# Two graph layers on one core: W loaded in halves earlier in the weight stream, and VectorE operands moved to PSUM

## The chip, the cores and the metric

The kernel runs on 1 core of one Trainium2 chip. The metric is device time in microseconds (us) of one execution, as the median of several runs. Engines are named as in the profile: PE (TensorE matmul, PEld its weight loads), DVE (VectorE), ACT (ScalarE), POOL (GpSimd), SP (SyncE, here only issuing DMAs).

## The reference, cut to what matters

All is float32; x is 96 x 1024 (nodes by features), and there are 3168 edges.

```python
# layer 0: graph attention with 16 heads of 64
q = x @ wq.T + bq;  k = x @ wk.T + bk;  v = x @ wv.T + bv
q2 = (q @ wiq.T + biq);  k2 = (k @ wik.T + bik);  v2 = (v @ wiv.T + biv)   # split in heads
mask = full((N, N), -inf); mask[src, dst] = softplus(edge_type_weights)[edge_type - 1]  # + diagonal
scores = einsum('hnd,hmd->hnm', q2, k2) * scale + mask[None]
out = einsum('hnm,hmd->hnd', softmax(scores), v2)
x = layernorm(x + out @ wo.T + bo)
# layer 1: graph attention with one head
h = x @ W
al = h @ a[:d];  ar = h @ a[d:]
e = exp(-leaky_relu(al[src] + ar[dst], 0.1))
rowsum = segment_sum(e, src);  h_prime = segment_sum(e[:, None] * h[dst], src) / (rowsum + EPS)
x = layernorm(x + elu(h_prime))
```

## The kernel before

**The stream.** The seven 1024 x 1024 matrices of layer 0 are read in 28 tiles of 256 rows, 1 MB each: tiles 0 to 3 are wq, 4 to 7 wk, 8 to 11 wiq, 12 to 15 wik, 16 to 19 wv, 20 to 23 wiv, 24 to 27 wo. A tile lands in one of six places of `raw`, DVE transposes it in two instructions into one of six places of `wt` (`transpose_tile`), and PE multiplies it. A tile's load may be issued once DVE has transposed the tile six before it. Each tile is loaded in four bands of 32 partitions, two issued by SP and two by ACT. SP issues its loads in order, with nothing between them. ACT issues its bands between its other work; `LOADS_AT` says behind which tile's evacuation. W of layer 1 (`gat_w`, 4 MB) stays in SBUF as `w_cols` and is loaded in four quarters of 256 columns, one behind each of the tiles in `GAT_W_AFTER`.

**What each engine does, in its own fixed order.** All order is written by hand; engines meet only by semaphores.

- PE: `column_products` for tiles 0 to 19, with the edges' small products between them (`spread_keys` at tiles 4 to 7, the count of edges at `EDGES_AT`, the scores behind tile 16); `row_products` for tiles 20 to 23, which make v2; `transpose_probs`, `mix_heads` (probabilities times v2, into oT) and `project` (oT times wo). Then the graph layer.
- ACT: `evacuate` brings each column product out of PSUM. It also does the softmax's `exps`, `evacuate_probsT`, `evacuate_v2` and `add_up`, which sums one of POOL's products along its row.
- DVE: the transposes; `compare_keys` (which edge of equal keys is the last); `read_edges`, `build_mask` and `read_count`; `mask_scores` and `scale_probs` for each of four banks of scores; `evacuate_oT`; `products_with_a`; `residual_1`; the layer norms.
- POOL: the constants, the small loads, edge encodings (`dst_val` is the last), then W times a. For eight chunks k of W and two halves (sides) of a there are 16 row sums; POOL multiplies 14 of them (`POOL_TURNS`), each 128 x 1024, into three rooms in turn, and ACT sums them. A product can start only when the sum three turns before it is done, since it takes over its room. Then `wsum`, the sum of the first columns of W over k, and at last a power for each layer norm's variance.

In the kernel before, POOL waits for the whole of W (`gat_w_in`, four semaphores) ahead of its first product. `gat_a_all`, a spread over columns, is made by DVE behind tiles 13 and 14. In `scale_probs` and in `build_mask` both operands of the two-input instructions are in SBUF.

The names in the profile are those of the storage: `gat_w_sb` is W, `wa_prod` and `scratch` are the rooms of POOL's products, `qT` is oT at the end, `vT` the layer's output, `late` holds probsT and v2.

Of the kernel before, what the change touches and what calls it, by code (L numbers as in the profile page):

```python
# [30 lines left out]
def build(nc, x, src, dst, edge_type_5, etw, wq, bq, wk, bk, wv, bv, wiq, biq, wik, bik, wiv, biv, wo, bo,  # L31
# [62 lines left out]
    with ctx:  # L94
# [224 lines left out]
        def load_gat_w(queue, g, bands):  # L319

            gw = gat_w.rearrange("(a k b) n -> a b k n", a=4, k=KC)
            cols = slice(TR * g, TR * g + TR)
            for a in bands:
                queue.dma_start(w_cols[32 * a:32 * a + 32, :, cols], gw[a, :, :, cols]).then_inc(gat_w_in[g], 16)

        def load(queue, tile, bands):

            load_bands(queue, tile, bands)
            if tile in GAT_W_AFTER:
                load_gat_w(queue, GAT_W_AFTER.index(tile), bands)  # L330
# [801 lines left out]
```

## Time and profile before

| | |
|---|---|
| median of 3 runs | 146.72 us (145.52 to 147.69) |
| profiled execution, its own time | 146.31 us |
| its span | 144.6 us |
| PE busy | 126.1 us (87%) |
| DVE busy | 108.5 us (75%) |
| POOL busy | 77.4 us (54%) |
| ACT busy | 54.1 us (37%) |
| read from HBM | 34.06 MB |

1.7 us of the profiled time lie outside its span. The profile shows one execution; times within it are counted from the start of the span. A matmul of float32 stands as two records. A busy PE is not PE at its peak. The granted clock of PE was 0.996 of full speed over the span.

### The profile page before, as it was taken

How to read it: one execution, taken by the hardware profiler on the slowest of the kernel's cores; microseconds unless marked ns; L12 is line 12 of the kernel's file. 1: busy time of each engine (PE TensorE's matmuls, PEld its weight loads, DVE VectorE, ACT ScalarE, POOL GpSimd, SP SyncE). 2: the span in 40 equal slices, each digit the busy share in tenths (PEclk: the TensorE clock that was granted, in tenths of full speed). 3: DMA queues.
4: the chain of work that ended last, by engine and by line, in shares of the span. 5: the costliest groups of instructions: out<-in, count | busy, mean ns of one | idle time of the engine just before them, and what ended most of it. 6: DMA issues, size and time to landing. Idle time of an engine off the chain costs nothing.

```text
span 144.6 us, 3919 instructions
## 1 busy us (share of the span) xinstructions
PE 126.1 (87%) x1598; PEld 112.6 (78%) x1598; DVE 108.5 (75%) x207; ACT 54.1 (37%) x158; POOL 77.4 (54%) x76
## 2 busy tenths in 40 slices
PE   5978869999995999999998789959979999999920
PEld 5867759898885999999998778736769998977810
DVE  0266378579999999888174999999999955855462
ACT  3111202446863510221113458961976330163210
POOL 6998479999400840000009995692399999300010
PEclk9999999999999999999999999999999999999998
DMA  4999999999999999999999999999930000000003
GB/s 119 255 261 267 318 346 345 346 346 344 347 345 348 347 344 348 344 347 345 345 347 346 349 351 350 317 348 347 232 83 7 5 0 5 0 0 0 0 0 109
DMA packets 36306, 34.71 MB, mean 240 GB/s; under 512 B 3112, under 2 KB 36080, under 8 KB 36288
## 3 DMA queue, kind: packets, MB, share of 16 engines
q1 hardware_dynamic: 18144, 17.57, 40.7%
q10 hardware_dynamic: 17600, 16.78, 38.6%
q8 instruction: 12, 0.20, 0.6%
q0 software_dynamic: 544, 0.12, 0.6%
q14 instruction: 6, 0.05, 0.1%
HBM read 34.06 MB, written 0.39 MB: 238 GB/s over the span
## 4 chain that ended last, share of the span: by engine, by line
DMA 35%; DVE 27%; issue 20%; PE 11%; SPq 4%; POOLq 0%; POOL 0%; DVEq 0%; ACT 0%
DVE wt L631 18%; DMA raw<-in_L_gnn_wk 9%; DMA raw<-in_L_gnn_wv 9%; DMA raw<-in_L_gnn_wiv 8%; PE misc L999 8%; DMA raw<-in_L_gnn_wq 6%; DVE scratch L642 4%; DMA x_nodes<-in_x 3%; SPq L301 2%; SPq L305 2%; PE acc L1038 1%; PE misc L861 1%; DVE small L696 1%; DVE probs L684 1%; PE wide L1078 1%
## 5 line engine op out<-in xcount | busy, mean ns | idle before, releaser
L631 DVE STREAM_TRANSPOSE wt<-raw 128x1024 f32<-128x1024 f32 x56 | 66.2, 1220 | 17.2 <-DMA raw<-in_L_gnn_wq 7.1
L899 PE MATMUL acc<-xT,wt 128*64 128x96 f32 (+1 forms) x576 | 40.6, 258 | 5.3 <-DVE wt L631 3.9
L899 PEld LDWEIGHTS acc<-xT,wt 128*64 128x64 f32 (+1 forms) x576 | 38.1, 155 | 8.1 <-DVE wt L631 3.2
L442 POOL TENSOR_TENSOR wa_prod<-gat_w_sb,gat_a_all 128x1024 f32<-128x1024 f32 x10 | 23.2, 2342 | 30.7 <-DMA gat_w_sb<-in_L_gnn_W 24.0
L913 PE MATMUL wide<-wt,vT 128*96 128x256 f32 x64 | 14.7, 383 | 2.0 <-DVE wt L631 2.0
L899 PE MATMUL acc<-qT,wt 128*64 128x96 f32 (+1 forms) x192 | 13.2, 257 | 1.8 <-DVE wt L631 1.8
L913 PEld LDWEIGHTS wide<-wt,vT 128*96 128x96 f32 x64 | 10.1, 163 | 5.8 <-DVE wt L631 2.6
L899 PEld LDWEIGHTS acc<-qT,wt 128*64 128x64 f32 (+1 forms) x192 | 12.7, 155 | 2.3 <-issue 2.1
L509 ACT ACTIVATE wa_prod<-wa_prod 128x1024 f32<-128x1024 f32 x10 | 10.5, 1053 | 8.6 <-POOL wa_prod L442 8.5
L899 PE MATMUL acc<-kT,wt 128*64 128x96 f32 (+1 forms) x192 | 13.1, 257 | 0.0
L899 PEld LDWEIGHTS acc<-kT,wt 128*64 128x64 f32 (+1 forms) x192 | 12.7, 155 | 0.2
L999 PE MATMUL misc<-qT,wt 128*64 128x96 f32 x256 | 11.0, 247 | 1.0 <-DVE qT L736 1.0
L999 PEld LDWEIGHTS misc<-qT,wt 128*64 128x64 f32 x256 | 10.6, 137 | 1.3 <-DVE qT L736 1.2
L515 ACT ACTIVATE apart<-node_ids,edge_cols 128x96 f32<-128x96 f32 x25 | 7.2, 363 | 8.6 <-DVE wt L631 6.6
L454 POOL TENSOR_TENSOR small<-small 96x1 f32<-96x1 f32 x2 | 1.1, 566 | 16.1 <-DVE small L700 16.1
L442 POOL TENSOR_TENSOR scratch<-gat_w_sb,gat_a_all 128x1024 f32<-128x1024 f32 x4 | 8.8, 2194 | 1.1 <-ACT scratch L509 1.1
L642 DVE SCALAR_TENSOR_TENSOR scratch<-misc,edge_cols,later 128x128 f32<-128x128 f32 x25 | 7.0, 346 | 0.0
L500 ACT ACTIVATE probs<-probs,small 96x96 f32<-96x96 f32 x16 | 5.8, 360 | 1.7 <-issue 1.3
L426 POOL TENSOR_SCALAR probs<-probs 128x2400 bf16<-128x2400 bf16 x1 | 6.3, 6298 | 0.1
L491 ACT ACTIVATE qT<-acc,biasT 128x96 f32<-128x96 f32 x8 | 2.3, 336 | 9.7 <-PE acc L899 9.7
L1038 PE MATMUL acc<-gat_w_sb,vT 128*96 128x256 f32 (+1 forms) x32 | 5.9, 330 | 0.0
L446 POOL TENSOR_TENSOR wsum<-wsum,gat_w_sb 128x384 f32<-128x384 f32 x6 | 5.6, 930 | 0.5
(171 smaller groups left out, 169.2 us busy)
## 6 DMA issues: line engine op xcount, KB each, us to landing
raw<-in_L_gnn_wq SPq DMA_DIRECT2D x17, 128.0 KB, 8.2
raw<-in_L_gnn_wiq SPq DMA_DIRECT2D x8, 256.0 KB, 11.3
raw<-in_L_gnn_wiq ACTq DMA_DIRECT2D x8, 256.0 KB, 11.3
raw<-in_L_gnn_wik SPq DMA_DIRECT2D x8, 256.0 KB, 10.9
raw<-in_L_gnn_wik ACTq DMA_DIRECT2D x8, 256.0 KB, 11.2
gat_w_sb<-in_L_gnn_W ACTq DMA_DIRECT2D x8, 256.0 KB, 11.8
gat_w_sb<-in_L_gnn_W SPq DMA_DIRECT2D x8, 256.0 KB, 12.4
raw<-in_L_gnn_wv ACTq DMA_DIRECT2D x8, 256.0 KB, 12.0
```

The source lines that it names most:

```text
L426: nc.gpsimd.tensor_scalar(src_hot, src_hot, 0.0, None, ALU.is_equal).then_inc(src_hot_ready, 1)
L442: nc.gpsimd.tensor_tensor(products[turn % 3], w_cols[:, k, :], gat_a_all[:, side, :], ALU.mult).then_inc(wa_prod_ready, 1)
L446: ins = nc.gpsimd.tensor_tensor(wsum[:, :], wsum[:, :], w_cols[:, k, 0:3 * P], ALU.add)
L500: nc.scalar.activation(probs[:, hh, :], probs[:, hh, :], ACT.Exp, bias=col(NMAX + 4 * b + slot_of(hh)), accum_out=col(ROWSUM + 4 * b + slo ...
L509: nc.scalar.activation(products[turn % 3], products[turn % 3], ACT.Copy, accum_out=wa[:, k, side:side + 1]).then_inc(wa_ready, 1)
L515: last = nc.scalar.activation(apart[:, j, :], node_ids[:, :], ACT.Square, scale=-1.0, bias=edge_cols[:, 1, DG * g + j:DG * g + j + 1])
L631: nc.vector.transpose(o, i).then_inc(wt_ready, 1)
L642: last = nc.vector.scalar_tensor_tensor(out=junk[0:EP, at + j * EP:at + (j + 1) * EP], in0=misc[g % 4][0:EP, j * EP:(j + 1) * EP], scalar= ...
L899: last = nc.tensor.matmul(acc[turn % 2][c:c + cols, j * N:(j + 1) * N], wt[:, slot, at:at + cols], rhs[:, k, :], start=(k == 0), stop=(k = ...
L913: last = nc.tensor.matmul(wide[t // 2][0:N, (t % 2) * TR:(t % 2 + 1) * TR], vT[:, k, :], wt[:, slot, k * TR:(k + 1) * TR], start=(i == 0), ...
L999: last = nc.tensor.matmul(misc[2 + t // 2][c:c + PROJECT_COLS, i * N:(i + 1) * N], wt[:, tile % NWT, at:at + PROJECT_COLS], oT[:, k, :], s ...
L1038: last = nc.tensor.matmul(acc[part][0:N, 0:cols.stop - cols.start], yT[:, k, :], gat_w_sb[:, k, cols], start=(k == 0), stop=(k == KC - 1))
```

## The change

Five edits, all in the order of work or the place of operands. No arithmetic changes.

1. W is loaded in four pieces by halves of k and halves of the columns (512 columns wide instead of 256), each a unit of the stream of its own. The two pieces of the first half of k stand behind tiles 12 and 13, those of the second half behind tiles 21 and 22. `LOADS_AT` names units. ACT issues tiles 20, 21, 25, 26 and 27 at other places.
2. POOL multiplies eight turns (chunks 0 to 3, both sides) once the first half of W is in, then adds the first four chunks for `wsum`, and does the other six turns and four additions behind the second half. ACT's sums follow by `SUMS_AT`.
3. `build_mask` keeps `part` and `term` in PSUM (bank wide1) and stands behind tile 17; `scale_probs` writes its reciprocals to PSUM. Masks are made at tiles 18 to 21. `evacuate_oT` stands behind tiles 24 and 26.
4. `compare_keys` is spread over tiles 6 to 11.
5. The loads of a and of the edge type weights come behind the edges' on POOL; PE transposes a behind tile 7 instead of 2. DVE spreads it behind tiles 12 and 13. X_ROWS and SP_MORE shift a few rows and one band between the queues of SP and ACT.

```diff
-    GAT_W_AFTER = (14, 15, 16, 17)
+    W_UNITS = tuple(range(TILES, TILES + 4))
+    UNITS = (*range(13), W_UNITS[0], 13, W_UNITS[1], *range(14, 22), W_UNITS[2], 22, W_UNITS[3], *range(23, TILES))
...
+    KEYS_AT = {6: (0, 1), 7: (2,), 8: (3,), 9: (4,), 10: (5,), 11: (6,)}
+    GAT_A_AT = 7
     ETW_AT = 9
+    SPREAD_AT = (12, 13)
     EDGES_AT = 12
+    SUMS_AT = {13: (0, 1), 14: (2,), 15: (3, 4), 16: (5,), 17: (6, 7)}
...
-    MASK_AT = (17, 18, 20, 21)
+    MASK_AT = (18, 19, 20, 21)
...
-    X_ROWS = 64
-    SP_MORE = {(2, 0): 2}
+    X_ROWS = 56
+    SP_MORE = {(3, 1): 2}
-    LOADS_AT = {0: (5,), 1: (6,), 2: (7,), 3: (8, 9), 4: (10, 11), 5: (12,), 6: (13,), 7: (14,), 9: (15,), 10: (16,),
-                12: (17,), 13: (18,), 14: (19,), 15: (20,), 16: (21,), 17: (22,), 18: (23,), 19: (24,)}
+    LOADS_AT = {0: (5,), 1: (6,), 2: (7,), 3: (8, 9), 4: (10,), 5: (11,), 6: (12,), 7: (W_UNITS[0], 13),
+                8: (W_UNITS[1],), 9: (14,), 10: (15,), 11: (16,), 12: (17,), 13: (18,), 14: (19, 20), 15: (21,),
+                16: (W_UNITS[2],), 17: (22, W_UNITS[3]), 18: (23,), 19: (24,)}
...
         def load_gat_w(queue, g, bands):
             gw = gat_w.rearrange("(a k b) n -> a b k n", a=4, k=KC)
-            cols = slice(TR * g, TR * g + TR)
+            ks = slice(KC // 2 * (g // 2), KC // 2 * (g // 2) + KC // 2)
+            cols = slice(HALF * (g % 2), HALF * (g % 2) + HALF)
...
@@ gpsimd
-            for g in range(4):
+            for g in range(2):
                 pool.wait_ge(gat_w_in[g], 64)
+            products(range(0, KC))
             link(nc.gpsimd.tensor_tensor(wsum[:, :], w_cols[:, 0, 0:3 * P], w_cols[:, 1, 0:3 * P], ALU.add))
+            for k in range(2, KC // 2):
+                link(nc.gpsimd.tensor_tensor(wsum[:, :], wsum[:, :], w_cols[:, k, 0:3 * P], ALU.add))
+            for g in range(2, 4):
+                pool.wait_ge(gat_w_in[g], 64)
+            products(range(KC, POOL_TURNS))
+            for k in range(KC // 2, KC):
...
@@ scalar
             exps(2)
             load(act, T_WO + 1, ODD_BANDS)
-            add_up((3,))
             exps(1)
-            add_up((4,))
+            load(act, T_WO + 2, ODD_BANDS)
             exps(3)
-            load(act, T_WO + 2, ODD_BANDS)
-            add_up((5,))
+            load(act, T_WO + 3, ODD_BANDS)
+            evacuate_v2(0)
+            add_up((8, 9, 10))
             evacuate_probsT((0, 2))
-            evacuate_v2(0)
-            load(act, T_WO + 3, ODD_BANDS)
-            add_up((6, 7, 8))
+            add_up((11, 12))
+            evacuate_v2(1)
             evacuate_probsT((1, 3))
-            add_up((9,))
-            evacuate_v2(1)
-            add_up(range(10, POOL_TURNS))
+            add_up((13,))
...
@@ vector, build_mask
+                part, term = wide[1][0:N, N:2 * N], wide[1][0:N, 2 * N:3 * N]
...
+                    link(nc.vector.tensor_scalar(term, part, float(w), etw_soft[:, w:w + 1], ALU.is_equal, ALU.mult))
+                    ins = nc.vector.tensor_tensor(mask[:, :], mask[:, :], term, ALU.add)
...
@@ vector, scale_probs
-                link(nc.vector.reciprocal(col(ROWINV + 4 * b, 4), col(ROWSUM + 4 * b, 4)))
+                inverse = misc[b][0:N, 4 * N:4 * N + 4]
+                link(nc.vector.reciprocal(inverse, col(ROWSUM + 4 * b, 4)))
```

On ACT the place is between the exponentials of the last bank and the graph layer. L526 and L545 are `evacuate_probsT`, L532 and L551 `evacuate_v2`, L509 and L528 `add_up`. Before:

```order
75 L305 DMA raw<-in_L0_gnn_wo 32x8x256 x2
76 L509 ACTIVATE scratch,gat_w_sb<-scratch 128x1024
77 L526 ACTIVATE late<-misc0 96x384
78 L526 ACTIVATE late<-misc2 96x384
79 L532 ACTIVATE late<-wide0 96x512
80 L305 DMA raw<-in_L0_gnn_wo 32x8x256 x2
81 L509 ACTIVATE wa_prod,gat_w_sb<-wa_prod 128x1024 x2
82 L509 ACTIVATE scratch,gat_w_sb<-scratch 128x1024
83 L526 ACTIVATE late<-misc1 96x384
84 L526 ACTIVATE late<-misc3 96x384
```

In the changed kernel, at the same place:

```order
77 L311 DMA raw<-in_L0_gnn_wo 32x8x256 x2
78 L551 ACTIVATE late<-wide0 96x512
79 L528 ACTIVATE scratch,gat_w_sb<-scratch 128x1024
80 L528 ACTIVATE wa_prod,gat_w_sb<-wa_prod 128x1024 x2
81 L545 ACTIVATE late<-misc0 96x384
82 L545 ACTIVATE late<-misc2 96x384
83 L528 ACTIVATE scratch,gat_w_sb<-scratch 128x1024
84 L528 ACTIVATE wa_prod,gat_w_sb<-wa_prod 128x1024
85 L551 ACTIVATE late<-wide1 96x512
86 L545 ACTIVATE late<-misc1 96x384
87 L545 ACTIVATE late<-misc3 96x384
```

The last load has moved ahead of the evacuations; three sums (turns 8, 9, 10) now stand ahead of the first pair of them and two more (11, 12) ahead of the second.

On POOL the place is behind `dst_val` (L441). L452 are the products in the changed kernel, L458, L460 and L465 the additions for `wsum`:

```order
55 L441 TENSOR_TENSOR late<-late,edge_work 128x25x96
56 L452 TENSOR_TENSOR wa_prod<-gat_w_sb,gat_a_all 128x1024 x2
57 L452 TENSOR_TENSOR scratch<-gat_w_sb,gat_a_all 128x1024
58 L452 TENSOR_TENSOR wa_prod<-gat_w_sb,gat_a_all 128x1024 x2
59 L452 TENSOR_TENSOR scratch<-gat_w_sb,gat_a_all 128x1024
60 L452 TENSOR_TENSOR wa_prod<-gat_w_sb,gat_a_all 128x1024 x2
61 L458 TENSOR_TENSOR wsum<-gat_w_sb 128x384
62 L460 TENSOR_TENSOR wsum<-wsum,gat_w_sb 128x384 x2
63 L452 TENSOR_TENSOR scratch<-gat_w_sb,gat_a_all 128x1024
64 L452 TENSOR_TENSOR wa_prod<-gat_w_sb,gat_a_all 128x1024 x2
65 L452 TENSOR_TENSOR scratch<-gat_w_sb,gat_a_all 128x1024
66 L452 TENSOR_TENSOR wa_prod<-gat_w_sb,gat_a_all 128x1024 x2
```

Before, the 14 products stood in one row, with all of `wsum` behind them. Now half of `wsum` stands behind the eighth product, and the wait for the second half of W is between it and the ninth.

On DVE the place is around tile 24, with L646 the transposes (two for a tile), L747 and L750 the scaling and L756 `evacuate_oT`:

```order
56 L747 RECIPROCAL misc1<-small 96x4
57 L750 TENSOR_TENSOR probs<-probs,misc1 96x4x96
58 L747 RECIPROCAL misc3<-small 96x4
59 L750 TENSOR_TENSOR probs<-probs,misc3 96x4x96
60 L646 STREAM_TRANSPOSE wt<-raw 128x4x8x32 x2
61 L756 TENSOR_TENSOR qT<-acc0,biasT 128x384
62 L646 STREAM_TRANSPOSE wt<-raw 128x4x8x32 x4
63 L756 TENSOR_TENSOR qT<-acc1,biasT 128x384
```

Before, four transposes (tiles 24 and 25) stood ahead of the first evacuation, and four (26 and 27) between it and the second; now the second stands ahead of tile 27.

## Rows read from the trace of the kernel before

**Rows 1.** The page's 40 equal slices: DMA busy tenths and GB/s.
```profile
DMA  4999999999999999999999999999930000000003
GB/s 119 255 261 267 318 346 345 346 346 344 347 345 348 347 344 348 344 347 345 345 347 346 349 351 350 317 348 347 232 83 7 5 0 5 0 0 0 0 0 109
```
**Rows 2.** The chain of waits around `project`: start us, us, what.
```profile
106.95 0.46 DVE qT L736
...
107.45 1.54 PE misc L999 x32
...
109.79 9.39 PE misc L999 x224
119.18 1.90 PE acc L1038 x8
```
**Rows 3.** DVE's timeline, tiles 15 and 18: start, us, what, idle before.
```profile
60.65 2.37 DVE L631 STREAM_TRANSPOSE wt<-raw 128x1024 f32<-128x1024 f32 x2 [0.46 <-DMA raw<-in_L_gnn_wik]
...
79.08 2.37 DVE L631 STREAM_TRANSPOSE wt<-raw 128x1024 f32<-128x1024 f32 x2 [2.08 <-DMA raw<-in_L_gnn_wv]
```
**Rows 4.** DVE's timeline from 81 us: masks, transposes, scalings, oT, a product.
```profile
81.37 0.71 DVE L684 SCALAR_TENSOR_TENSOR probs<-misc,mask 96x96 f32<-96x96 f32 x4
...
82.58 4.83 DVE L631 STREAM_TRANSPOSE wt<-raw 128x1024 f32<-128x1024 f32 x4
...
92.25 1.97 DVE L730 TENSOR_TENSOR probs<-probs,small 96x384 f32<-96x384 f32 x1
...
96.59 2.22 DVE L730 TENSOR_TENSOR probs<-probs,small 96x384 f32<-96x384 f32 x1
...
101.86 0.55 DVE L730 TENSOR_TENSOR probs<-probs,small 96x384 f32<-96x384 f32 x1
...
106.88 0.52 DVE L736 TENSOR_TENSOR qT<-acc,biasT 128x384 f32<-128x384 f32 x1
...
113.54 3.27 DVE L720 SCALAR_TENSOR_TENSOR raw<-gat_w_sb,gat_a_all 128x1024 f32<-128x1024 f32 x1
```
**Rows 5.** POOL's timeline: `dst_val`, products with a (L442), `wsum` (L446).
```profile
47.94 4.21 POOL L432 TENSOR_TENSOR late<-late,edge_work 128x2400 bf16<-128x2400 bf16 x1 [0.60 <-ACT late L518]
76.19 3.95 POOL L442 TENSOR_TENSOR wa_prod<-gat_w_sb,gat_a_all 128x1024 f32<-128x1024 f32 x2 [24.04 <-DMA gat_w_sb<-in_L_gnn_W]
...
91.44 5.00 POOL L442 TENSOR_TENSOR wa_prod<-gat_w_sb,gat_a_all 128x1024 f32<-128x1024 f32 x2 [1.59 <-ACT wa_prod L509]
...
103.36 4.32 POOL L442 TENSOR_TENSOR wa_prod<-gat_w_sb,gat_a_all 128x1024 f32<-128x1024 f32 x2 [4.96 <-ACT wa_prod L509]
...
117.61 5.97 POOL L446 TENSOR_TENSOR wsum<-wsum,gat_w_sb 128x384 f32<-128x384 f32 x6
```
**Rows 6.** DVE's timeline: the mask's first and last step, the count's read.
```profile
64.15 0.27 DVE L665 TENSOR_SCALAR weight_term<-mask_part,etw_soft 96x96 f32<-96x96 f32 x1
...
66.22 0.26 DVE L667 TENSOR_TENSOR mask<-mask,weight_term 96x96 f32<-96x96 f32 x1
...
75.38 0.22 DVE L676 TENSOR_SCALAR absentT<-wide 96x96 f32<-96x96 f32 x1
```
**Rows 7.** PE's timeline: tiles 9 to 11, tiles 20 and 21, transposes of probs.
```profile
45.35 10.31 PE L899 MATMUL acc<-qT,wt 128*128 128x96 f32 x128 [1.57 <-DVE wt L631]
...
87.67 7.12 PE L913 MATMUL wide<-wt,vT 128*96 128x256 f32 x32
...
100.09 0.83 PE L1011 MATMUL misc<-ident,probs 96*96 96x96 f32 x8
```
**Rows 8.** ACT's timeline: a sum, v2, two evacuations of probsT.
```profile
95.17 1.04 ACT L509 ACTIVATE scratch<-scratch 128x1024 f32<-128x1024 f32 x1
96.12 0.19 ACT L509 ACTIVATION_READ_ACCUMULATOR scratch<-scratch 128x1 f32 x1
...
101.38 0.59 ACT L532 ACTIVATE late<-wide 96x512 f32<-96x512 f32 x1
...
106.18 0.86 ACT L526 ACTIVATE late<-misc 96x384 f32<-96x384 f32 x2 [0.82 <-PE misc L1011]
```

More of the change, by code:

```diff
@@ L321, in load_gat_w, with load @@
             gw = gat_w.rearrange("(a k b) n -> a b k n", a=4, k=KC)
-            cols = slice(TR * g, TR * g + TR)
+            ks = slice(KC // 2 * (g // 2), KC // 2 * (g // 2) + KC // 2)
+            cols = slice(HALF * (g % 2), HALF * (g % 2) + HALF)
             for a in bands:
[L324 to L330, printed above, removed]
+                queue.dma_start(w_cols[32 * a:32 * a + 32, ks, cols], gw[a, :, ks, cols]).then_inc(gat_w_in[g], 16)
+        def load(queue, unit, bands):
+            if unit < TILES:
+                load_bands(queue, unit, bands)
+            else:
+                load_gat_w(queue, unit - TILES, bands)
         block = ctx.enter_context(nc.Block())
@@ L339, in _ @@
                     load_half(sp, tile, j, half_bands(tile, j)[0])
-            for tile in range(HALVED_LOADS, TILES):
-                load(sp, tile, EVEN_BANDS)
+            for unit in UNITS[HALVED_LOADS:]:
+                load(sp, unit, EVEN_BANDS)
             for half in range(2):
@@ L508, in add_up @@
                     act.wait_ge(wa_prod_ready, turn + 1)
-                    nc.scalar.activation(products[turn % 3], products[turn % 3], ACT.Copy,
+                    nc.scalar.activation(rooms[turn % 3], rooms[turn % 3], ACT.Copy,
                                          accum_out=wa[:, k, side:side + 1]).then_inc(wa_ready, 1)
@@ L540, in _ @@
                         "p (k c) -> p k c", k=4), ACT.Copy).then_inc(edge_cols_ready, 1)
-                    nc.scalar.activation(gat_a_cols[:, :], misc[3][:, P:P + NA], ACT.Copy
-                                         ).then_inc(gat_a_cols_ready, 1)
-                for later_tile in LOADS_AT.get(tile, ()):
-                    load(act, later_tile, ODD_BANDS)
+                if tile == GAT_A_AT:
+                    act.wait_ge(gat_a_psum, 1)
+                    nc.scalar.activation(gat_a_cols[:, :], wide[1][:, 0:NA], ACT.Copy).then_inc(gat_a_cols_ready, 1)
+                for unit in LOADS_AT.get(tile, ()):
+                    load(act, unit, ODD_BANDS)
                 if tile == 3:
@@ L549, in _ @@
                     place_dst(g)
-                if tile == 12:
+                if tile == 10:
                     act.wait_ge(etw_pre, 1)
@@ L758, in _ @@
                     dve.wait_ge(xT_ready, 2)
-                if tile in (13, 14):
-                    side = tile - 13
+                if tile in SPREAD_AT:
+                    side = SPREAD_AT.index(tile)
                     dve.wait_ge(gat_a_cols_ready, 1)
@@ L768, in _ @@
                     dve.wait_ge(pool_const, 1)
[L769 to L772 removed]
+                for g in KEYS_AT.get(tile, ()):
+                    compare_keys(g)
+                if tile == EDGES_AT + 1:
+                    soften_weights()
+                if tile == EDGES_AT + 2:
                     read_edges()
[L774 removed]
                 if tile == EDGES_AT + 5:
                     read_count()
[L777 removed]
+                    build_mask()
+                if tile == MASK_AT[0]:
                     dve.wait_ge(mask_ready, 1)
@@ L782, in _ @@
                     scale_probs(b)
-                if tile == 25:
+                if tile == 24:
                     evacuate_oT(0)
-            evacuate_oT(1)
+                if tile == 26:
+                    evacuate_oT(1)
             products_with_a((6, 7))
@@ L944, in _ @@
                         spread_keys(g)
+                if tile == GAT_A_AT:
+                    pe.wait_ge(gat_a_in, 16)
+                    nc.tensor.transpose(wide[1][:, 0:NA], wa_prod[0:NA, 1, F - P:F], ident[0:NA, 0:NA]
+                                        ).then_inc(gat_a_psum, 1)
                 if tile == EDGES_AT:
```

62 lines of the change are left out of this document (26 added, 36 removed).

## The prediction, made before the changed kernel ran

> **What bounds the kernel now.** I began with the page. Its slices show the DMA engines full from 15 us to about 101 us at 344 to 351 GB/s, with one dip to 317, and then running out [rows 1]. The first two thirds are therefore a stream of 32 megabyte units (28 weight tiles, 4 of W), and what can be won there is order, not bytes. The chain of waits then names the end: DVE's evacuation of qT (oT of the first half) at 106.95, the 256 matmul records of `project` without a gap from 107.45 to 119.1, and behind them the graph layer [rows 2]. From 119.18 to the end, 25.4 us, the chain holds nothing that this change edits, so **the question is when `project` starts**. Its own work is 119.11 - 107.45 = 11.7 us with `mix_heads(1)` inside.
>
> Why 107.45? DVE's timeline shows two different stages. Tiles 15, 16, 17 and 18 are each waited for, from 60.65 to 79.08 [rows 3]: there W lies between the tiles and DVE is starved. They are the 17th, 19th, 21st and 23rd units of the stream, so a unit takes (79.08 - 60.65) / 6 = 3.07 us. From 79.08 on the tiles come every 3.07 us, but DVE needs 2.38 for a tile (four transposes in 4.8), 1.2 for a bank of masked scores and 0.65 to 2.4 for a bank's scaling, and it has next to no idle time until `project` runs. Two scalings took 1.97 and 2.22 us beside a product of POOL, one without it 0.55 [rows 4]. So DVE is behind at the end because it starved earlier. POOL shows the same twice over: it sat 24 us until W was in, at 76.19 [rows 5].
>
> **Part 1, W in halves.** By halves of k, the first half of W follows tiles 12 and 13 (units 14 and 16) and the second follows 21 and 22 (units 25 and 27). With 3.07 us a unit, tile 14 comes at 60.65, where tile 15 came before; tiles 17 to 21 at 69.9, 72.9, 76, 79.1 and 82.2, which is 3 to 6 us sooner; tile 22 at 88.3; the last of W at 79.08 + 4 x 3.07 = 91.4; tiles 23 to 27 at 94.4, 97.5, 100.6, 103.6, 106.7 as in the order before. W's packets double in length. If nothing else changes that gives nothing; one unit every 3.07 us is what the whole steady stage shows, and I keep it. The Trainium skill (DMA: Bandwidth & Descriptors, Specifications) puts HBM at about 358 GB/s for a core, above the 347 here; if only the four W units ran at that pace, W would end some 0.4 us sooner, an estimate from that page. No row here shows packets of that length in the steady stage.
>
> **Part 2, DVE replayed from tile 17.** Transpose 69.9 to 72.3. The read of the count costs 0.3, from 75.38 to 75.69 before [rows 6]. The mask now stands here: eight linked steps, 64.15 to 66.5 before or 0.295 each [rows 6], with the cast some 2.7, to 75.3. Then, at 2.38 and 1.2: tile 18 and its bank to 78.9, tile 19 to 82.5, 20 to 86.1, 21 to 89.7. A scaling to 90.35, tile 22 to 92.7, a scaling to 93.4. Tile 23 waits for its data: 94.4 to 96.8. Two scalings to 98.1, tile 24 to 100.5.
>
> This takes a scaling at 0.65 with POOL at work. The nearest rows: L736, a tensor_tensor with one operand in PSUM, took 0.52 beside a product of POOL; the scalings with both in SBUF took 1.97 and 2.22, and L720 3.27 [rows 4]. The change makes one operand of the scalings and of the mask's four additions PSUM, which is L736's kind, so I take 0.55, with 2.2 as the other end (a rival, below). The mask's steps I leave at 0.295. A rule on the other side stands in the Trainium skill (VectorE: DVE Perf Modes, Why PSUM operands drop a tier): a one-source fp32 operation loses its double pace with any operand in PSUM. On 96 columns that would be about 0.05 us for each of four terms, an estimate of 0.2 us in all; the one-source read of PSUM at 75.38 took 0.22 [rows 6], so the trace shows no such loss at this size.
>
> Spreading the key comparisons moves no work off DVE; it evens it. Before, tiles 7, 8 and 9 each stood behind eight comparisons, and PE waited 1.57 us for tile 9 at 45.35 [rows 7]. That wait goes. The last comparison moves behind two more tiles, 2 x 2.38 = 4.8 us, and POOL's `dst_val` with it, from 47.94 + 4.21 = 52.2 [rows 5] to about 57; PE, which asks for it behind tile 12, gets there at 45.35 + 10.31 + 2.9 - 1.6 = 57.0 [rows 7]. I cost it at nothing: PE has slack there, because the ends below hang on W. The cover is thin, and a miss moves PE's whole middle, but `project` only once it passes some 1.5 us, since in this replay PE waits for DVE again at tiles 20 and 22 and for ACT behind them. The two small loads leave POOL's list ahead of the edges and PE's transpose of `a` goes from tile 2 to 7; the stream's bytes are the same either way, so I take zero. X_ROWS and SP_MORE only shift rows between two queues.
>
> **Part 3, POOL and ACT.** POOL's first eight products now run from about 58.5, with DVE's spread of `a` behind tile 13, and end by about 76, well ahead. Turns 8 to 12 start at 91.4, when the second half of W is in. A product takes 2.16 (4.32 for two with DVE only transposing), with 1.98 and 2.50 as the ends [rows 5]: turn 10 ends at 97.9, turn 12 at 102.2. ACT now stands in order behind these. Its sum over a product takes 1.04 + 0.19 less an overlap, 1.15 [rows 8]. `add_up((8, 9, 10))` ends at 99.1 and only then `evacuate_probsT((0, 2))` goes, to 100.0. PE is ready for it sooner: tile 22 is multiplied by 92.7 + 3.6 = 96.3, transposes 0.8 to 97.1 [rows 7]. So ACT's wait for POOL is a **new wait on the path**. Then `mix_heads(0)` to 100.8, oT at 101.3 (before 107.4). PE does the second part of tile 23 and the transposes to 103.5. ACT takes turn 12 at 102.2 to 103.35, then v2 0.5 and two evacuations 0.86 [rows 8]: 104.8. There `project` starts, against 107.45: **2.65 us sooner**. Tile 27 waits for `evacuate_oT(1)` (107.6) and is ready at 110.0, while PE would want it at 109.8: 0.2 back. `project` ends at 104.8 + 11.7 + 0.2 = 116.7 against 119.1.
>
> Who is queued behind ACT's new waits: load 27 no longer, since it stands ahead of them (before, it was issued at 101 and the stream ran thin [rows 1]). Behind: only evacuations already counted. DVE waits at `evacuate_oT(0)` ahead of tile 25 till 100.8, later than the tile's arrival by 0.2 to 0.7, absorbed by tile 26's arrival. Turn 13 and the rest of wsum (4 x 1.0 [rows 5]) end by 108.4, where before wsum ended at 123.6, so POOL's power for the variance stays free.
>
> **Sum.** 2.4 us less. On the profiled execution's own 146.3 that is 143.9; against the median of 146.7 it is 144.3. I forecast 144.1.
>
> **Rivals.**
> (a) *The new wait is not there.* If products go at 1.98 and W comes somewhat early, turn 12 ends at 101 and PE itself sets the start: the transposes end at about 103, evacuation 0.9, `project` at 103.9, end 115.8. Gain 3.3, up to 4 if the stream's last tiles come earlier as well: 142.6 to 143.4. For it: the first pair took 3.95 [rows 5]. Against it: pairs beside transposes at 2.16.
> (b) *POOL slower.* A pair took 5.00 at 91.44 [rows 5]. Five at 2.5 end at 103.9, `project` starts at 106.5 and ends at 118.2 or so: gain 0.9 to 1.2, 145.5. Against: that pair stood beside the very scalings that move to PSUM.
> (c) *No effect*: W's place in the stream is only exchanged, and ACT, with its sums ahead of PE's evacuations at tiles 13 to 17, holds up PE as much as DVE did: 146.5. Against: a sum takes 1.15 us, one or two of them stand between evacuations that are 10.31 / 3 = 3.4 us apart [rows 7], and POOL has the products done by then.
> (d) *Slower: the operands in PSUM don't free the port.* Then the mask's additions stand beside turns 6 and 7 of POOL (up to 4.3 us lost) and four scalings beside turns 8 to 11 (1.4 to 1.65 each, as 1.97 and 2.22 against 0.55). DVE has 1 us of slack in all, at tile 23. Tile 24 ends near 107.3, tile 27 near 115.5, and PE needs five parts of 9.39 / 7 = 1.34 after it [rows 2], 6.8 with its wait: 122.3, 3.2 later than now, 149.9. It decides from the point where tile 27 ends later than 112.4, 2.4 us beyond my replay. Against it L736's two rows of 0.515. The Trainium skill (SBUF — State Buffer, Who interferes with whom) says that only VectorE operations with two SBUF inputs or in a two-port mode take the shared pair, and L736 agrees with 0.52 us.
>
> **Chances.** Forecast 0.45 (143.5 to 145.0), (a) 0.25, (b) 0.17, (c) 0.06, (d) 0.07. Two per cent of 146.7 is 2.9 us, about what a measurement can tell from no change; the border is at 143.8, so (a) and a quarter of the forecast's own spread are faster: 0.36. Slower 0.07, the rest within. The range 142.7 to 146.2 leaves out (d), most of (c), and the far end of (a).
>
> **What would show it.** Right: POOL's first product near 58, its ninth near 91.4; scalings at 0.55 beside it; no gap of DVE over 1 us between tiles 17 and 21; ACT's evacuations of probsT at about 99 and 104, each right behind a sum; `project` from about 104.8; 25.4 us behind it unchanged. Wrong: PE waits of over 1 us at tiles 12 to 14 (comparisons too late), scalings over 1.5 us, products at 2.5, a stream that is below 344 GB/s anywhere between 18 and 103 us, or another length of the tail.

## The result, and the profile after

The changed kernel takes **145.5 us** (median of 20 runs, 144.73 to 146.15), the kernel before 147.56 (20 runs, 145.52 to 148.63). The ratio is 0.990 (95% interval 0.988 to 0.992): about 1.0% or 1.5 us faster, where 2.4 us were forecast. It compares fast executions alone, without those of the kernel before that are over 1.5% above its fastest, and so is not the quotient of the two medians. The span of its profiled execution is 143.7 us.

The end first. The chain of waits of the changed kernel, start, us, what:

```profile
80.57 12.38 DMA gat_w_sb<-in_L_gnn_W
...
93.17 2.00 POOL scratch L452
95.17 4.29 POOL wa_prod L452 x2
...
99.48 1.15 ACT wa_prod L528 x2
100.63 0.76 ACT late L545 x2
...
101.43 0.87 PE acc L1007 x32
102.30 1.90 PE wide L933 x8
104.20 0.66 PE misc L1036 x8
...
106.25 1.54 PE misc L1024 x32
...
111.55 6.82 PE misc L1024 x160
118.37 1.90 PE acc L1063 x8
```

Read it upwards. `project` (L1024) starts at 106.25, where it stood at 107.45 [rows 2]. Ahead of it the chain goes as the replay had it: mixing, evacuation of probsT, ACT's sums, POOL's products, the last of W. Only W is late, by 1.8 us: 93.17 against the 91.4 of the replay. The graph layer begins at 118.3; from there to the end it is 25.4 us, as before.

The cause is in the slices (DMA busy tenths, GB/s):

```profile
DMA  2899999999999999999999999999940000000003
GB/s 111 241 298 326 338 291 345 329 346 349 349 347 337 317 316 320 338 351 347 347 349 346 326 315 327 324 347 351 347 159 7 5 0 5 0 0 0 0 0 109
```

The DMA engines are as full as in [rows 1], but move less: 316 to 320 GB/s in slices 14 to 16 and 315 to 327 in slices 23 to 26, exactly the two stretches in which W flows. By stages (start:end, us, busy us of PE, PEld, DVE, ACT and POOL with their counts, clock, DMA share, GB/s):

```profile
43.00:58.00 15.00, 14.90 (x216) 14.43 (x215) 13.41 (x29) 4.48 (x16) 4.74 (x3) 1.00 1.09 322
58.00:79.00 21.00, 19.83 (x286) 19.04 (x284) 16.75 (x30) 9.30 (x22) 18.22 (x10) 1.00 1.10 347
79.00:93.00 14.00, 12.84 (x112) 10.57 (x108) 13.83 (x28) 8.34 (x35) 1.68 (x2) 1.00 1.09 322
```

25 GB/s less over 15 + 14 us is 725 KB, or 2.1 us of a stream of 347 GB/s. This is one execution; experiment 3 shows how far others with the same loads of W differ from it. Half is lost by the first pair of pieces: tile 17 is transposed from 70.98, where the replay had 69.9.

DVE's timeline, the counterparts of [rows 4] and [rows 6]: the mask's first pair of steps, a scaling, tile 23, a scaling, `evacuate_oT(0)`:

```profile
73.86 0.32 DVE L685 TENSOR_SCALAR wide<-wide,etw_soft 96x96 f32<-96x96 f32 x1
74.21 0.25 DVE L686 TENSOR_TENSOR mask<-mask,wide 96x96 f32<-96x96 f32 x1
...
93.44 0.55 DVE L750 TENSOR_TENSOR probs<-probs,misc 96x384 f32<-96x384 f32 x1
96.06 2.37 DVE L646 STREAM_TRANSPOSE wt<-raw 128x1024 f32<-128x1024 f32 x2 [2.06 <-DMA raw<-in_L_gnn_wiv]
...
98.53 0.55 DVE L750 TENSOR_TENSOR probs<-probs,misc 96x384 f32<-96x384 f32 x1
...
102.37 0.56 DVE L756 TENSOR_TENSOR qT<-acc,biasT 128x384 f32<-128x384 f32 x1
```

All four scalings take 0.55 us beside POOL (1.97 and 2.22 in [rows 4]). DVE is no longer behind: it waits 2.06 us for tile 23. POOL's and ACT's timelines, the counterparts of [rows 5] and [rows 8]:

```profile
59.46 3.95 POOL L452 TENSOR_TENSOR wa_prod<-gat_w_sb,gat_a_all 128x1024 f32<-128x1024 f32 x2 [3.59 <-DVE gat_a_all L782]
...
93.17 2.00 POOL L452 TENSOR_TENSOR scratch<-gat_w_sb,gat_a_all 128x1024 f32<-128x1024 f32 x1 [12.41 <-DMA gat_w_sb<-in_L_gnn_W]
95.13 4.32 POOL L452 TENSOR_TENSOR wa_prod<-gat_w_sb,gat_a_all 128x1024 f32<-128x1024 f32 x2
```
```profile
99.48 1.06 ACT L528 ACTIVATE wa_prod<-wa_prod 128x1024 f32<-128x1024 f32 x1 [1.16 <-POOL wa_prod L452]
...
100.53 0.84 ACT L545 ACTIVATE late<-misc 96x384 f32<-96x384 f32 x2
```

The new wait is there: ACT stands 1.16 us for POOL's eleventh product, with PE's evacuation behind it. PE's timeline answers [rows 7]:

```profile
40.17 13.28 PE L919 MATMUL acc<-qT,wt 128*64 128x96 f32 x192
```

Tiles 8 to 11 run without the gap of 1.57 us.

### The profile page after: what moved, and what is told of

Its sections match the earlier page's. It is cut to its first block, busy times and chain, and to the rows that moved or that the text cites. A ratio compares the mean times of both kernels' runs of the same rounds, so it can differ in the third digit from the quotient of the medians.

```text
span 143.7 us, 3921 instructions
## 1 busy us (share of the span) xinstructions
PE 126.5 (88%) x1598; PEld 112.6 (78%) x1598; DVE 104.6 (73%) x207; ACT 54.1 (38%) x158; POOL 74.7 (52%) x76
## 4 chain that ended last, share of the span: by engine, by line
PE 34%; DMA 33%; issue 13%; DVE 6%; POOL 5%; ACT 3%; ACTq 3%; POOLq 0%; DVEq 0%
PE acc L919 22%; DMA raw<-in_L_gnn_wik 10%; DMA raw<-in_L_gnn_wk 9%; DMA gat_w_sb<-in_L_gnn_W 9%; PE misc L1024 6%; DMA raw<-in_L_gnn_wq 5%; DVE wt L646 4%; POOL wa_prod L452 3%; ACTq L322 2%; POOL scratch L452 1%; PE acc L1063 1%; PE wide L933 1%; PE acc L1007 1%; PE misc L991 1%; DVE small L715 1%
## 5 line engine op out<-in xcount | busy, mean ns | idle before, releaser
L646 DVE STREAM_TRANSPOSE wt<-raw 128x1024 f32<-128x1024 f32 x56 | 66.9, 1225 | 18.1 <-DMA raw<-in_L_gnn_wq 6.5
L452 POOL TENSOR_TENSOR wa_prod<-gat_w_sb,gat_a_all 128x1024 f32<-128x1024 f32 x10 | 21.6, 2185 | 4.8 <-DVE gat_a_all L782 3.6
L452 POOL TENSOR_TENSOR scratch<-gat_w_sb,gat_a_all 128x1024 f32<-128x1024 f32 x4 | 8.8, 2192 | 12.4 <-DMA gat_w_sb<-in_L_gnn_W 12.4
L528 ACT ACTIVATE wa_prod<-wa_prod 128x1024 f32<-128x1024 f32 x10 | 10.5, 1054 | 6.4 <-issue 2.8
L1024 PE MATMUL misc<-qT,wt 128*64 128x96 f32 x256 | 11.2, 247 | 1.6 <-issue 1.4
L1024 PEld LDWEIGHTS misc<-qT,wt 128*64 128x64 f32 x256 | 10.7, 137 | 2.1 <-issue 1.6
```

The costliest lines, as they stand in the source:

```text
L452: nc.gpsimd.tensor_tensor(rooms[turn % 3], w_cols[:, k, :], gat_a_all[:, side, :], ALU.mult).then_inc(wa_prod_ready, 1)
L528: nc.scalar.activation(rooms[turn % 3], rooms[turn % 3], ACT.Copy, accum_out=wa[:, k, side:side + 1]).then_inc(wa_ready, 1)
L646: nc.vector.transpose(o, i).then_inc(wt_ready, 1)
L1024: last = nc.tensor.matmul(misc[2 + t // 2][c:c + PROJECT_COLS, i * N:(i + 1) * N], wt[:, tile % NWT, at:at + PROJECT_COLS], oT[:, k, :], s ...
```

## The experiments

The kernel before was run beside each kernel, on the same chip, with medians of 146.94 to 147.41. Each ratio is to it. Stages and starts of instructions are from the one profiled execution of each kernel.

**1. W in packets of 1 KB: `w_1k`.** Each of W's pieces as two loads of 256 columns. A packet is one unbroken run of a row, so 256 columns of float32 make packets of 1 KB, and the 512 columns of the changed kernel 2 KB.

```diff
-                queue.dma_start(w_cols[32 * a:32 * a + 32, ks, cols], gw[a, :, ks, cols]).then_inc(gat_w_in[g], 16)
+                for half in (slice(cols.start, cols.start + TR), slice(cols.start + TR, cols.stop)):
+                    queue.dma_start(w_cols[32 * a:32 * a + 32, ks, half], gw[a, :, ks, half]).then_inc(gat_w_in[g], 16)
...
```

The engines' waits for W count to 128 instead of 64 with it.

> The changed kernel with each piece of W loaded by two DMAs of 256 columns (1 KB packets) instead of one of 512 (2 KB); place and bytes are the same. Theory P (packets): the 2 KB packets are why the stream ran at 322 GB/s from 43 to 58 us and from 79 to 93 us of the changed kernel's trace, against 347 around them, 2.1 us in all. Then those stretches go back to about 346, POOL's ninth product starts near 91.2 instead of 93.2, tile 23 near 94.2 instead of 96.1, project near 104.7 instead of 106.2, and the time falls by 1.2 to 1.8 us against the changed kernel (143.9 to 144.3 where that is 145.5). Rival Q (place): W between the tiles at those places, or the order of issues on the two queues, makes the dips; then they stay, and the time is that of the changed kernel within 0.4 us.

143.68 us, ratio 0.977 (0.972 to 0.981). Its stages, with the columns as above:

```profile
43.00:58.00 15.00, 14.89 (x218) 14.31 (x214) 14.36 (x30) 5.32 (x18) 4.75 (x3) 1.00 1.10 347
58.00:79.00 21.00, 20.71 (x307) 20.05 (x306) 16.75 (x31) 9.20 (x22) 19.03 (x11) 1.00 1.10 346
79.00:93.00 14.00, 12.43 (x95) 10.06 (x91) 13.83 (x28) 9.15 (x40) 2.57 (x2) 1.00 1.10 348
```

And its PE at the end:

```profile
104.45 1.54 PE L1025 MATMUL misc<-qT,wt 128*64 128x96 f32 x32 [1.39 <-issue]
...
116.50 1.97 PE L1064 MATMUL acc<-gat_w_sb,vT 128*96 128x256 f32 x8
```

POOL's ninth product starts at 91.36 (replay: 91.4), `project` at 104.45 (104.8) and it ends at 116.50 (116.7). With the stream at its old pace these steps of the replay hold to 0.4 us. `w_1k` is faster than both kernels, and no other version was faster.

**2. Packets of 4 KB: `w_4k`.** Pieces of two k and all 1024 columns.

> The changed kernel with W's pieces as two chunks of k by all 1024 columns: 4 KB packets, bytes and places the same. If a longer packet costs the stream more: the two stretches (43 to 58, 79 to 93 us) fall below the changed kernel's 322 GB/s, to 300 or so, and the time rises by 1 to 2 us above 145.5. If it is 2 KB alone, or the mixture of lengths: 320 GB/s or more, time within 0.6 us of 145.5.

148.9 us, ratio 1.010 (1.004 to 1.015). The stages:

```profile
43.00:58.00 15.00, 14.89 (x219) 14.31 (x214) 11.54 (x28) 4.66 (x16) 4.74 (x3) 1.00 1.08 295
58.00:79.00 21.00, 18.81 (x265) 18.08 (x263) 17.54 (x28) 8.86 (x20) 17.05 (x8) 1.00 1.10 341
79.00:93.00 14.00, 12.79 (x128) 11.02 (x127) 13.21 (x29) 7.59 (x31) 2.87 (x4) 1.00 1.08 297
```

At one size of load, 256 KB, 2 KB packets give 322 GB/s in the changed kernel (up to 342 in others, experiment 3) and 4 KB packets 295 to 297, with the DMA engines as busy. `project` starts at 109.59, and the kernel is some 3 us slower than the changed one, where 1 to 2 were expected.

**3. The number of loads apart from the length: `w_2k_two_dmas`.** `w_1k` had changed both, so here each piece is two loads of 128 KB with packets of 2 KB. The edit is shown against `w_1k`.

```diff
-                for half in (slice(cols.start, cols.start + TR), slice(cols.start + TR, cols.stop)):
-                    queue.dma_start(w_cols[32 * a:32 * a + 32, ks, half], gw[a, :, ks, half]).then_inc(gat_w_in[g], 16)
+                for two in (slice(ks.start, ks.start + 2), slice(ks.start + 2, ks.stop)):
+                    queue.dma_start(w_cols[32 * a:32 * a + 32, two, cols], gw[a, :, two, cols]).then_inc(gat_w_in[g], 16)
```

> The changed kernel with each of W's pieces issued as two DMAs of 128 KB, as in the fast kernel with 1 KB packets, but split by k (two k and 512 columns each), so that the packets stay 2 KB long. The kernel with 1 KB packets changed two things, the length of the packets and the number of DMAs; this keeps the number alone. Theory (length of the packets): the stream stays at about 322 GB/s where W flows, project at 105.8 to 106.6, 145.2 to 146. Rival (smaller DMAs let the two queues share the engines more evenly): 343 GB/s or more, project at 104.3 to 104.8, 143.5 to 144.

144.74 us, ratio 0.983 (0.974 to 0.991), `project` at 105.44.

```profile
43.00:58.00 15.00, 14.89 (x220) 14.31 (x217) 13.60 (x30) 5.30 (x18) 4.74 (x3) 1.00 1.09 337
...
79.00:93.00 14.00, 12.45 (x102) 10.13 (x98) 13.86 (x27) 8.66 (x38) 1.90 (x3) 1.00 1.09 335
```

By this trace alone 13 to 15 of the 25 GB/s come back with smaller loads. But other kernels below load W exactly as the changed one does, in 256 KB with 2 KB packets at the same places. Here `act_order` (experiment 7), both stretches, and then the first stretch of `operands_sbuf` (experiment 5), which comes before its edit can act:

```profile
43.00:58.00 15.00, 14.90 (x219) 14.31 (x215) 13.13 (x29) 4.66 (x17) 4.74 (x3) 1.00 1.09 340
...
79.00:93.00 14.00, 12.68 (x108) 10.37 (x104) 13.83 (x27) 8.41 (x36) 2.22 (x3) 1.00 1.09 334
```
```profile
43.00:58.00 15.00, 14.90 (x218) 14.32 (x215) 12.72 (x29) 4.63 (x16) 4.74 (x3) 1.00 1.09 342
```

`keys_old` (experiment 9) has 329 and 332. (The second stretch of `operands_sbuf`, 302, is no witness: its DVE is late there and frees the tiles' places late.) So 2 KB packets in 256 KB give 322 to 342 GB/s, from one trace to another, and the 337 and 335 of smaller loads lie inside that: no effect of the number of loads is shown. The length is what separates the kernels. The four with 1 KB packets have 345 to 348 in both stretches, all with 2 KB at most 342, `w_4k` 295 to 297. Large loads with 1 KB packets are no hindrance either: most tiles around W are loaded that way, in bands of 256 KB, at 347. Why traces with the same loads differ by 20 GB/s was not found, so the 2.1 us above are the loss of one execution; in the medians `w_1k` gains 1.8 us.

**4. The same pieces in the old places: `before_w_2k`.** The kernel before, W in pieces of half of k by 512 columns.

> The kernel before with only the shape of W's four pieces changed: half of k by 512 columns (2 KB packets), at the old places behind tiles 14 to 17. Theory P: the stream falls to about 300 GB/s while W flows (55 to 76 us by the trace of before), W is in about 2 us later (POOL's first product near 78 instead of 76.2), tile 18 near 81 instead of 79.1, and the end moves by 1 to 2 us: slower by 0.7 to 1.4 per cent. Rival Q: no change in the stream, the time of before within 0.4 us.

147.85 us, ratio 1.006 (1.002 to 1.010); POOL's first product at 77.14 (76.19 in [rows 5]), `project` at 108.59 (107.45). From 54 to 76 us the stream moves 340 GB/s against 346. The result lies between the two theories: the same packets cost here too, but 6 GB/s and not some 45. That 340 lies within the 322 to 342 of the new places, so whether the loss depends on the place is open.

**5. Operands back in SBUF: `operands_sbuf`.** The changed kernel with `mask_part`, `weight_term` and the reciprocals in SBUF as before.

```diff
-                part, term = wide[1][0:N, N:2 * N], wide[1][0:N, 2 * N:3 * N]
+                part, term = mask_part[:, :], weight_term[:, :]
...
-                inverse = misc[b][0:N, 4 * N:4 * N + 4]
+                inverse = small[0:N, 48 + 4 * b:48 + 4 * b + 4]
```

> The changed kernel with the mask's part and term and the scalings' reciprocals back in SBUF; nothing else. If operands in PSUM are what keeps VectorE clear of GpSimd's products: the scalings beside products go from 0.55 to about 2 us and the mask's additions from 0.25 to between 1 and 2 us where turns 6 and 7 run, VectorE is 3 to 8 us later at tile 22, and the kernel is slower than the changed one by 2 to 6 us. If they do not matter here: same time within 0.4 us.

149.95 us, ratio 1.020 (1.015 to 1.025), `project` at 110.84. DVE's mask in that kernel:

```profile
73.76 2.03 DVE L685 CAST mask_part<-latest_i 96x96 f32<-96x96 int32 x1
75.82 2.27 DVE L687 TENSOR_SCALAR weight_term<-mask_part,etw_soft 96x96 f32<-96x96 f32 x1
78.13 0.84 DVE L688 TENSOR_TENSOR mask<-mask,weight_term 96x96 f32<-96x96 f32 x1
...
81.90 0.26 DVE L688 TENSOR_TENSOR mask<-mask,weight_term 96x96 f32<-96x96 f32 x1
```

The mask ends at 82.1 instead of 76.3, and the four scalings take 1.97, 0.56, 1.24 and 2.15 us instead of 0.55 each. DVE is on the chain of waits from there to tile 27. Without the operands in PSUM the change loses. Instructions with one source lose as well as those with two: the cast took 2.03 and the first term 2.27 beside a product. In the changed kernel, also beside a product, the cast took 0.24 with only its output in PSUM, and the term 0.32 with source and output there. The Trainium skill (SBUF — State Buffer, Who interferes with whom) counts cast and tensor_scalar among those that can take the pair of ports shared with GpSimd; by that rule these two rows are what to expect, and they agree.

**6. The scalings alone: `before_scale_psum`.** The kernel before with one edit, the reciprocals in PSUM.

```diff
-                link(nc.vector.reciprocal(col(ROWINV + 4 * b, 4), col(ROWSUM + 4 * b, 4)))
+                inverse = misc[b][0:N, 4 * N:4 * N + 4]
+                link(nc.vector.reciprocal(inverse, col(ROWSUM + 4 * b, 4)))
...
```

> The kernel before with one edit: scale_probs writes its reciprocals to PSUM (the mask's operands stay in SBUF, since GpSimd has no product there). Two of the four scalings, 1.97 and 2.22 us beside products, go to 0.55. VectorE has no idle time from 79 to 112 us there, so 3.0 us come off its chain at tile 23; the stream then sets tiles 24 to 27 and takes some back. Expected 1.5 to 2.5 us less than before (0.983 to 0.990). If VectorE is not the bound in that stretch: under 0.5 us.

144.86 us, ratio 0.984 (0.979 to 0.990). DVE's timeline shows what it buys:

```profile
93.05 0.55 DVE L731 TENSOR_TENSOR probs<-probs,misc 96x384 f32<-96x384 f32 x1
...
95.99 0.55 DVE L731 TENSOR_TENSOR probs<-probs,misc 96x384 f32<-96x384 f32 x1
```

Two scalings beside products give back 3.1 us of [rows 4], and `project` starts at 106.05. This small edit gains as much as the whole change or more (0.984 against 0.990, with intervals that just overlap): the rest of the change, with W in 2 KB packets, adds nothing to it that can be measured.

**7. ACT's order: `act_order`.** The changed kernel with the first evacuation of probsT behind two sums instead of three, and the second ahead of turns 12 and 13.

```diff
-            add_up((8, 9, 10))
+            add_up((8, 9))
             evacuate_probsT((0, 2))
-            add_up((11, 12))
+            add_up((10, 11))
             evacuate_v2(1)
             evacuate_probsT((1, 3))
-            add_up((13,))
+            add_up((12, 13))
```

> The changed kernel with ScalarE's order changed: add_up((8, 9)), evacuate_probsT((0, 2)), add_up((10, 11)), evacuate_v2(1), evacuate_probsT((1, 3)), add_up((12, 13)). Theory A (ScalarE's wait for GpSimd's products sets the start of project): the first evacuation of probsT starts near 98.4 instead of 100.5, mix_heads(0) near 100.5 instead of 101.4, the second evacuations near 104.0 instead of 105.3, project near 105.0 instead of 106.2, time 0.9 to 1.4 us less. Rival: TensorE, or the last tile (which would then be the one that is waited for), takes over at once, and less than 0.4 us comes.

144.6 us, ratio 0.984 (0.978 to 0.989). PE's timeline:

```profile
103.98 1.54 PE L1024 MATMUL misc<-qT,wt 128*64 128x96 f32 x32 [0.82 <-issue]
...
110.14 6.82 PE L1024 MATMUL misc<-qT,wt 128*64 128x96 f32 x160 [1.02 <-DVE wt L646]
116.89 1.97 PE L1063 MATMUL acc<-gat_w_sb,vT 128*96 128x256 f32 x8
```

`project` starts 2.3 us sooner and ends 1.4 sooner: the wait of 1.02 us for tile 27 takes the difference. Not all of the 1.4 is ACT's order, because the stream ran faster in this execution (340 and 334 GB/s against 322, experiment 3). The last of W is in at 92.52 instead of 93.17, and DVE transposes tile 26 from 104.99 instead of 105.87, each time as soon as its data are there. In the changed kernel DVE then waited 0.42 us for PE ahead of `evacuate_oT(1)`; here it doesn't wait, and tile 27 follows 1.4 us sooner. Of these, 0.9 come from tile 26's earlier data and some 0.5 from the order. So ACT's wait was real and on the path, but tile 26's data stand about 0.5 us behind it. The medians alone, 144.6 against 145.5, don't separate the two.

**8. Both: `w_1k_act_order`.**

> Both edits that gained alone, together: W by 1 KB packets and ScalarE's order add_up((8, 9)), evacuate_probsT((0, 2)), add_up((10, 11)), evacuate_v2(1), evacuate_probsT((1, 3)), add_up((12, 13)). Alone they took the changed kernel to 143.7 and 144.6. If ScalarE's wait still sets the start of project: project from about 103.0 instead of 104.5, but the last tile cannot be transposed before about 108.7, so TensorE waits about 1 us for it and 1.0 us comes: 142.6 to 142.9. If the stream's end (tile 27) already sets it all: 143.3 or more.

143.76 us, ratio 0.977 (0.971 to 0.984): no better than `w_1k`. `project` starts at 103.24, but:

```profile
109.94 6.82 PE L1025 MATMUL misc<-qT,wt 128*64 128x96 f32 x160 [1.18 <-DVE wt L647]
```

The work behind tile 27 starts at 109.94, where `w_1k` has 109.75. In `w_1k` DVE waited only 0.18 us for PE ahead of `evacuate_oT(1)`, so there was no more to gain: with the stream repaired its last tiles set the end, and an earlier start of `project` waits for them. This is the rival of the expectation.

**9. Key comparisons back at tiles 6 to 9,** once with 1 KB packets (`w_1k_keys_old`) and once as changed (`keys_old`).

```diff
-    KEYS_AT = {6: (0, 1), 7: (2,), 8: (3,), 9: (4,), 10: (5,), 11: (6,)}
+    KEYS_AT = {6: (0, 1), 7: (2, 3), 8: (4, 5), 9: (6,)}
```

> The changed kernel with W by 1 KB packets, and the key comparisons back at tiles 6 to 9 in pairs. In the prediction spreading was worth nothing at the end: TensorE waits 1.5 us for tile 9 again, its middle is up to 1.5 us later, and project starts where it did, time within 0.4 us of 143.7. Rival: TensorE's middle sets tiles 18 to 22, and 0.5 to 1.5 us are lost.

145.64 us, ratio 0.988 (0.981 to 0.994): 1.1% over `w_1k`, and my expectation missed. A loss like the rival's came, but by another way. PE's wait of 1.56 us for tile 9 is back, and it comes to the end by way of the stream: `project` at 106.33. ACT's queue, issue times of its loads (ACTq), first in `w_1k`, then in `w_1k_keys_old`:

```profile
62.36 0.34 ACT L511 ACTIVATE k2T<-acc,biasT 128x96 f32<-128x96 f32 x1 [5.27 <-PE acc L920]
62.37 0.32 ACTq L311 DMA_DIRECT2D raw<-in_L_gnn_wv  x1
```
```profile
64.38 0.34 ACT L511 ACTIVATE k2T<-acc,biasT 128x96 f32<-128x96 f32 x1 [5.27 <-PE acc L920]
64.39 0.32 ACTq L311 DMA_DIRECT2D raw<-in_L_gnn_wv  x1
```

ACT issues its bands behind evacuations, these wait for PE, and so PE's 2.0 us are carried into the loads. The stream has a hole from 66 to 71 us, down to about 200 GB/s: in these 5 us one of the two queues of loads moved 0.35 MB instead of 0.83 in `w_1k`, the other 0.90 and 0.88. Over 58 to 79 us that is 325 GB/s (346 in `w_1k`), and tile 23 is transposed at 96.25 instead of 94.22. A smaller hole (341 over the same stage) stands in `w_1k_rows_old` (experiment 11), whose comparisons are spread, so the late issue isn't the only thing that can open it.

> The changed kernel with W's pieces as it has them (packets of 2 KB), and only the key comparisons back at tiles 6 to 9 (two behind each of 6, 7, 8). Theory (ACT's issue): PE gets 1.5 to 2 us later to tiles 9 to 12, ACT's bands of the next tiles go out that much later behind the evacuations, and the stream thins out at about 65 to 71 us, as it did with 1 KB packets (there 58 to 79 us fell from 346 to 325 GB/s): 145.5 to 147, project from 107.3 or later. Rival (cover): with 2 KB packets the stream is slower already, more requests are in flight when ACT issues, so the later issue is hidden: within 0.4 us of the changed kernel (project at 106 to 106.6), 58 to 79 us at 340 GB/s or more.

145.94 us, ratio 0.993 (0.989 to 0.998); the changed kernel has 0.990 (0.988 to 0.992). Its profile shows PE's wait of 1.57 us again but 341 GB/s from 58 to 79 us, and `project` at 105.83; that is the rival's picture. Whether the spreading is worth something in the changed kernel as it stands isn't settled; if so, some 0.4%.

**10. Key comparisons in the kernel before: `before_scale_keys`.** Experiment 6 with the spreading added.

> The kernel before with two edits: the scalings' reciprocals in PSUM, and the key comparisons spread over tiles 6 to 11. Nothing else of the change; W stays behind tiles 14 to 17 in packets of 1 KB. Theory (issue): PE's wait of 1.57 us for tile 9 goes, but the stream of the kernel before is full at 344 to 351 GB/s through 41 to 90 us without it, so there is nothing to win at its end: within 0.4 us of the scalings alone (ratio 0.984), project at 105.7 to 106.1. Rival (PE): PE's middle carries through to the end and project starts up to 1.5 us sooner, ratio 0.975.

144.8 us, ratio 0.988 (0.984 to 0.992): as without it (144.86), though its PE no longer waits for tile 9. The theory held. There the stream stands at 347 GB/s from 58 to 79 us in any case.

**11. The early part: `w_1k_rows_old`.** `w_1k` with the rows of x and the extra band as before.

```diff
-    X_ROWS = 56
-    SP_MORE = {(3, 1): 2}
+    X_ROWS = 64
+    SP_MORE = {(2, 0): 2}
```

> The changed kernel with W in 1 KB packets, and X_ROWS and SP_MORE as in the kernel before (64 rows of x, the extra band at tile 2 instead of 3). It asks where the dip to 280 to 300 GB/s at 18 to 22 us comes from, which only the kernels with the change's early part show. If from the rows shifted between SP and ACT: the dip goes, everything after it stands 0.3 to 0.5 us sooner, 143.2 to 143.4. If from the small loads, or from ACT's issue behind tiles 0 to 2: the dip stays, 143.5 to 143.9.

144.25 us, ratio 0.985 (0.980 to 0.990), `project` at 104.79. The slices, GB/s, first of `w_1k`, then of this kernel:

```profile
GB/s 104 236 290 323 341 280 345 340 336 347 349 347 346 346 344 348 347 347 344 343 351 347 348 349 346 348 347 351 344 118 7 5 0 5 0 0 0 0 0 111
```
```profile
GB/s 118 244 276 301 306 346 348 340 330 346 350 346 349 345 346 350 347 350 320 338 347 346 348 345 345 346 346 350 344 114 7 5 0 5 0 0 0 0 0 111
```

The dip of slice 6 (280) goes, but slices 3 to 5 are lower. The first nine sum to 2595 and 2609, and to 2603 in [rows 1]: the shift of rows moves the dip and no bytes, and the gain that was expected from a vanished dip did not come. The intervals of the two kernels overlap.

## Why the prediction was off

The direction, the path and the new wait were right; the gain was too large by about 0.9 us. By its own steps:

- **The step that failed** is in Part 1, the term "W's packets double in length. If nothing else changes that gives nothing; one unit every 3.07 us is what the whole steady stage shows, and I keep it." It was mis-sized: where W flows, the stream moves 322 GB/s instead of 347 in the profiled execution, which costs 2.1 us over both stretches. The last of W is in at 93.17 (91.4 in the replay), tile 23 is transposed at 96.06 (94.4), ACT's third sum ends at 100.6 (99.1), `project` starts at 106.25 (104.8) and ends at 118.3 (116.7). `w_1k` changes just W's loads and brings all of them back, and 1.8 us of the median; all four kernels with 1 KB packets have the full pace there, and none with longer ones. The prediction said that no row showed such packets, and yet gave that cost no bounds: the range took in 145.5 only by way of rival (b), whose mechanism, slow products, did not occur (2.00, and 4.32 for two). The estimate from the Trainium skill (DMA: Bandwidth & Descriptors, Specifications), by which W would have ended 0.4 us sooner, lay on the other side of what was measured. The prediction's own sign of being wrong, a stream below 344 GB/s between 18 and 103 us, came true, though as it was drawn it held for the kernel before as well, with its slice of 317 in [rows 1].
- *Part 2, the scalings* at 0.55 with an operand in PSUM: 0.55 in all four. *The mask* at some 2.7 us: 2.8. Its additions take 0.25, its terms 0.32 where before 0.27. That is the 0.05 us each that was estimated from the Trainium skill (VectorE: DVE Perf Modes, Why PSUM operands drop a tier) and that the prediction set aside; the measurement sides with the page, and in all it is 0.2 us. The row of 0.22 us at 75.38, on which the prediction set it aside, had no counterpart in SBUF to be compared with.
- *The key comparisons,* "I cost it at nothing". The changed kernel can't say (experiment 9). With the stream at full pace they are worth 1.1%. The prediction looked for the cost in PE's slack; it runs over ACT, which issues loads behind PE's evacuations.
- *The small loads* at zero were not tested by themselves. *The shift of rows* at zero: no effect in the sum of the early slices.
- *Part 3.* ACT's wait for POOL was there (1.16 us) and on the chain of waits. But it decided only some 0.5 us in the changed kernel and 0.2 in `w_1k`, since tile 26's data came close behind it (experiments 7 and 8). The wait for tile 27 that was set at 0.2 us stands at 0.17 in `w_1k`. The tail of 25.4 us is unchanged.
- *The rivals.* (a) did not come: the wait was there. (c) did not: the change has an effect, though the two lines of experiment 6 have it alone. (d) describes `operands_sbuf`, where the operands don't free the port, and not the changed kernel. Its price, 149.9 against a median of 149.95, is partly luck: the mask lost 5.6 us where (d) allowed 4.3, the four scalings 3.7 where it had 5.6 to 6.6, and in the profiled execution, which took 151.03, `project` ended at 123.8 and not at 122.3.

The question of what each part gives has this answer: the scalings' operand in PSUM 1.6% on the kernel before; W in halves with the orders that go with it some 0.7% more if the packets are 1 KB long (0.977 against 0.984, with intervals that overlap a little), and nothing that could be measured with 2 KB.

## What to carry to other kernels

In a kernel that streams at the limit of its DMAs, the shape of a load is part of its cost: when a load is cut in another direction, look at GB/s and not at the busy share, which reads 9 in both cases. Put a small operand of a VectorE instruction in PSUM where GpSimd works beside it, first and by itself, before reordering work. And where an engine issues loads between its other work, a wait anywhere ahead of it can come back as a hole in the stream, here some 20 us later. And before a small difference between two kernels is put down to an edit, look in other traces how far the same stage varies without it: here the 322 of one trace was 342 in another.

## What the hardware showed that was not expected

- The length of packets against the stream's rate, loads of 32 partitions, W mixed with tiles at the changed kernel's places: 1 KB 345 to 348 GB/s (four kernels), 2 KB 322 to 342 (five kernels), 4 KB 295 to 297 (one). The Trainium skill (DMA: Bandwidth & Descriptors, Specifications) asks for at least 512 B for the full rate; all three lengths are above that, and here they differ by up to 15%. What makes the longer ones slow was not found.
- ACT stands still while the issue of one of its loads lasts, and that is not always short. In the changed kernel its exponentials of 0.38 us wait behind the issue of a load of wo that takes 2.38:

```profile
87.07 2.38 ACTq L311 DMA_DIRECT2D raw<-in_L_gnn_wo  x1
89.50 0.38 ACT L519 ACTIVATE probs<-probs,small 96x96 f32<-96x96 f32 x1 [2.07 <-issue]
```

Others of its issues take 0.32 us. This one stood behind many loads not yet landed (some 12 us from issue to landing in that stretch); that the queue was full is a guess. ACT had slack there, so it cost nothing here.
